# A hybrid transformer block on one core: numerators of the attention in two buffers, queries rotated in place, new instruction orders

### Which function is being tuned?

```python
def reference(x, w_qkv, w_o, wq, wk, wv, wo, gate_w, base_w, base_b, lora_A, lora_B):
    x = x + attn_a(layernorm(x), w_qkv, w_o)
    x = x + ffn(layernorm(x), gate_w, base_w, base_b, lora_A, lora_B)
    x = x + attn_b(layernorm(x), wq, wk, wv, wo)
    x = x + ffn(layernorm(x), gate_w, base_w, base_b, lora_A, lora_B)
    return x

def attn(x):                          # 32 query heads, 8 key heads, 16 wide, float32
    q, k, v = rope(x @ Wq), rope(x @ Wk), x @ Wv
    p = softmax(causal(q @ k.T / 4))
    return (p @ v) @ Wo

def ffn(x):                           # 8 experts, the best 2 of each row, rank 16
    w = softmax(top2(x @ gate_w.T))
    return x @ base_w.T + base_b + 2 * sum_e(w_e * (x @ A_e.T) @ B_e.T)
```

### What was edited?

The tile `ND` (numerators and broadcast totals of one half) and the numerators' part of `EF` give way to `Nu`, which has two buffers taken in turn by halves, and `De` for the broadcast totals. `oe` writes each value of the PSUM tile once (256 and 256 columns) where it wrote 512 and 256; for the last half it also writes `NL_`. It waits for `ol` of the half before the last one, not for that of the last. The totals are fetched with two DMAs, from `Nu` and from `EF`, and the DMA that fills the odd partitions of the numerators (`nd`) is a step of its own, behind these two. The first product of the rotation of the query chunks goes back into `Qf` from the second slot on (into `R` for the first slot only), waits for the swap that reads `Qf` and no longer for the spreading of the slot before; the sum goes into `Qf`, and `R` is written by `rl` alone. `Qf`'s next copy waits for `rl` (for the key chunk: `ra`), no longer for `rc`. The lists of all five engines and the numbers of the PSUM tiles are new.

```diff
-        EF = sb("EF", [P, 2, 2, 2, 128], F32)
-        ND = sb("ND", [P, 2, 2, 2, 128], F32)
+        EF = sb("EF", [P, 2, 2, 128], F32)
+        Nu = sb("Nu", [P, 2, 2, 2, 128], F32)
+        De = sb("De", [P, 512], F32)
...
+        def turned(s, b):
+            return Qf[:, chunks(b), :] if s else (R[:, 2 * b:2 * b + 2, :] if b < 2 else R[:, 5:6, :]).bitcast(F32)
...
         def rope_rc(e, w, s, b):
...
-            for gg in range(4):
-                w.wait_ge(S[f"st{gg}"], 48 * s)
-            e.tensor_tensor(roped(b).bitcast(F32), Qf[:, chunks(b), :], trigs(0, b),
-                            ALU.mult).then_inc(S[f"rc{b}"], 1)
+            w.wait_ge(S["sw0" if b < 2 else "sw2"], 32 * (s + 1) if s else 0)
+            e.tensor_tensor(turned(s, b), Qf[:, chunks(b), :], trigs(0, b), ALU.mult).then_inc(S[f"rc{b}"], 1)
...
-            e.tensor_tensor(r if b < 2 else q, r, q, ALU.add).then_inc(S[f"ra{b}"], 1)
+            e.tensor_tensor(Qf[:, chunks(b), :] if b < 2 else q, turned(s, b), q, ALU.add).then_inc(S[f"ra{b}"], 1)
...
         def normalise(e, w, h):
...
-            e.tensor_tensor(n, n, d, ALU.mult).then_inc(S["mu"], 1)
+            n = Nu[:, h % 2, :, :, :].rearrange("p q j t -> p (q j t)")
+            e.tensor_tensor(n, n, De[:, :], ALU.mult).then_inc(S["mu"], 1)
...
             def xc(h):
...
-                e.dma_start(Lc[:, :], EF[1:P:8, :, :, :, :].rearrange("p o q j t -> p (o q j t)")).then_inc(S["lc"], 16)
-                e.dma_start(ND[1:P:2, 0, :, :, :], EF[0:P:2, 1, :, :, :]).then_inc(S["xc"], 16)
+                for o, src in enumerate((Nu[1:P:8, h % 2, :, :, :], EF[1:P:8, :, :, :])):
+                    e.dma_start(Lc[64 * o:64 * o + 64, :], src.rearrange("p q j t -> p (q j t)")).then_inc(S["lc"], 16)
+
+            def nd(h):
+                w.wait_ge(S["lc"], 32 * (h + 1))
+                e.dma_start(Nu[1:P:2, h % 2, :, :, :], EF[0:P:2, :, :, :]).then_inc(S["xc"], 16)
...
             def qe(s, b, j):
...
-                w.wait_ge(S[f"rc{b}"], s)
+                w.wait_ge(S[f"rl{b}" if b < 2 else "ra2"], s)
...
             def oe(h, q, j):
...
-                else:
-                    w.wait_ge(S["ol"], h)
+                w.wait_ge(S["ol"], h - 1)
                 src = T[j][:, q, :].rearrange("p (j o t) -> p o j t", j=2, o=2)
-                copy(EF[:, :, q, :, :], src)
+                copy(EF[:, q, :, :], src[:, 1, :, :])
                 if h == LAST:
-                    copy(NL_[:, :, q, :, :], src).then_inc(S[f"oe{q}"], 1)
-                else:
-                    copy(ND[:, 0, q, :, :], src[:, 0, :, :]).then_inc(S[f"oe{q}"], 1)
+                    copy(NL_[:, :, q, :, :], src)
+                copy(Nu[:, h % 2, q, :, :], src[:, 0, :, :]).then_inc(S[f"oe{q}"], 1)
```

The start of the DMA queue's list, as one example of the new orders:

```diff
-            first(0); first(1); rows(1); const("iden"); load(0); load(1); load(2); load(3); const("trig")
+            first(0); first(1); const("iden"); rows(1); load(0); load(1); load(2); load(3); load(4); load(5)
```

More of the change, by code:

```diff
@@ L358, in _ @@
[L358 to L362, removed]
@@ L403, in _ @@
-            mr(63, 1); xc(30); rd(30); rr(30); xq(31, 0); xq(31, 1); store(11); store(12); store(13); store(14)
-            store(15)
+            first(0); first(1); const("iden"); rows(1); load(0); load(1); load(2); load(3); load(4); load(5)
+            const("minus"); load(6); load(7); load(12); rows(2); load(13); const("mask"); const("trig"); sw(0, 0)
+            load(14); sw(0, 2); rows(3); st(0, 0); st(0, 2); st(0, 1); load(15); load(16); st(1, 1); st(1, 0)
+            st(1, 2); sw(1, 2); sw(1, 0); st(2, 0); st(2, 1); st(3, 1); st(3, 0); st(2, 2); mr(0, 0); mr(0, 1)
@@ new lines, in _ @@
+            mr(1, 0); mr(1, 1); st(3, 2); load(8); rows(4); load(9); mr(2, 0); mr(2, 1); st(4, 0); st(4, 1); st(4, 2)
+            st(5, 2); st(5, 0); xc(0); mr(3, 0); mr(3, 1); st(6, 0); st(5, 1); sw(2, 2); rd(0); nd(0); st(6, 2)
+            st(6, 1); rr(0); st(7, 2); sw(2, 0); st(7, 0); mr(4, 0); mr(4, 1); xc(1); st(7, 1); mr(5, 0); mr(5, 1)
+            nd(1); rd(1); rr(1); mr(6, 0); mr(6, 1); mr(7, 0); st(8, 0); mr(7, 1); load(10); const("iota"); st(8, 2)
+            load(11); st(8, 1); sw(3, 2); st(9, 0); st(10, 0); const("bias"); xc(2); st(9, 1); st(10, 1); st(9, 2)
@@ new lines, in _ @@
+            B(19, 0, 3, ("m", 64)); qkvA(6, 0, 2, 2); A(21, 1, 1, ("fl", 7)); B(19, 1, 0, ("ml", 21))
+            qkvA(6, 0, 3, 2); B(19, 2, 3, ("ex", 58)); qkvA(6, 1, 0, 2); qkvA(6, 1, 1, 2)
+            front("f", 7, 0, ("ex", 59)); B(20, 0, 3, ("ex", 60)); qkvA(6, 1, 2, 2); qkvA(6, 1, 3, 2)
+            A(21, 2, 1, ("m", 65)); A(22, 0, 0, ("fl", 8)); PV(9, 3, ("ex", 61)); A(22, 1, 2, ("qe1", 7))
+            fA(3, 0, 0, 1, ("m", 66)); fA(3, 0, 1, 1); front("a", 14, 3, ("oe1", 10)); M2(21, 0, ("m", 67))
@@ new lines, in _ @@
+            M2(39, 2, ("fx", 16)); oM(8, 1, 0, 0); oM(8, 1, 1, 0); B(37, 2, 1, ("al", 24))
+            qkvB(11, 0, 0, 3, ("ml", 39)); qkvB(11, 0, 1, 3); qkvB(11, 0, 2, 3); oM(8, 1, 2, 0); oM(8, 1, 3, 0)
+            B(38, 0, 1, ("ex", 114)); B(38, 1, 2, ("ml", 40)); oM(8, 0, 2, 0); oM(8, 0, 3, 0)
+            B(38, 2, 1, ("ex", 115)); qkvB(11, 0, 3, 3); PV(18, 2, ("ex", 116)); A(40, 0, 0, ("ox", 18))
+            B(39, 0, 1, ("ex", 117)); qkvB(11, 1, 0, 3); A(40, 1, 2, ("oe1", 19)); qkvB(11, 1, 1, 3)
@@ new lines, in _ @@
+            qkvB(14, 1, 3, 3); A(52, 0, 1, ("ox", 24)); A(52, 1, 2, ("ex", 152)); A(52, 2, 0, ("ex", 153))
+            PV(24, 3, ("qe2", 15)); B(51, 0, 1, ("m", 157)); qkvA(14, 0, 0, 2, ("m", 158))
+            front("f", 22, 3, ("oe1", 25)); qkvA(14, 0, 1, 2); M2(52, 1, ("ex", 154)); B(51, 1, 0, ("m", 159))
+            qkvA(14, 0, 2, 2); qkvA(14, 0, 3, 2); A(53, 0, 1, ("ml", 53)); A(53, 1, 0, ("ex", 155))
+            B(51, 2, 3, ("fl", 23)); qkvA(14, 1, 0, 2); qkvA(14, 1, 1, 2); front("f", 23, 3, ("ex", 156))
@@ new lines, in _ @@
+            front("f", 30, 0, ("fl", 30)); fB(14, 1, 0, 2); fB(14, 1, 1, 2); fB(14, 1, 2, 2); fW(14, 1, ("ox", 32))
+            fB(14, 1, 3, 2); front("f", 31, 3, ("fg", 15)); fC(14, 1, 2); fC(14, 0, 2); fA(15, 0, 0, 1, ("ll", 15))
+            fA(15, 0, 1, 1); fA(15, 1, 0, 1); fA(15, 1, 1, 1); fB(15, 0, 0, 0, ("fl", 31)); fB(15, 0, 1, 0)
+            fB(15, 0, 2, 0); fB(15, 0, 3, 0); fB(15, 1, 0, 0); fB(15, 1, 1, 0); fW(15, 3, ("fl", 32)); fB(15, 1, 2, 0)
+            fB(15, 1, 3, 0); fC(15, 1, 0); fC(15, 0, 0)
@@ L887, in rh @@
                 if b < 2:
-                    copy(Rh[:, 2 * b:2 * b + 2, :], R[:, 2 * b:2 * b + 2, :].bitcast(F32)).then_inc(S[f"rh{b}"], 1)
+                    copy(Rh[:, 2 * b:2 * b + 2, :], Qf[:, 2 * b:2 * b + 2, :]).then_inc(S[f"rh{b}"], 1)
                 else:
@@ L911, in oe @@
                 w.wait_ge(S["xc"], 16 * h)
-                w.wait_ge(S["lc"], 16 * h)
+                w.wait_ge(S["lc"], 32 * h)
                 if h == LAST:
@@ L1083, in _ @@
+            high("f", 29, 0); fe(14, 3); norm("f", 30); gate_exp(14); gw(14); norm("f", 31); lora_high(14, 1)
+            high("f", 30, 0); high("f", 31, 3); fe(15, 1); gate_exp(15); gw(15); lora_high(15, 3)
         @block.vector
@@ L1274, in _ @@
-            mq(31, 1); lq(31, 0); lq(31, 1); low("f", 28, 2); low("f", 29, 0); ox(30, 3); stats("f", 30); ox(31, 3)
-            fE(14, 2); fG(14); stats("f", 31); gr(14); fx(26, 1); fx(27, 1); low("f", 30, 3); low("f", 31, 2)
-            lora_low(14, 1); fE(15, 3); fG(15); gr(15); lora_low(15, 1); fx(28, 0); fx(29, 0); fx(30, 2); fx(31, 2)
+            split_low_v(1); split_low_v(2); split_low_v(3); low("a", 2, 0); low("a", 3, 1); stats("a", 4)
+            stats("a", 5); rc(0, 0); rc(0, 1); rs_(0, 1); rc(0, 2); rs_(0, 0); ra(0, 0); ra(0, 1); rs_(0, 2); rl(0, 0)
@@ new lines, in _ @@
+            ra(0, 2); rl(0, 1); rl(0, 2); stats("a", 6); stats("a", 7); low("a", 4, 3); Am(0, 0, 1); Am(0, 1, 3)
+            Am(0, 2, 2); Am(1, 0, 1); Am(1, 1, 3); ml(0, 1); Am(1, 2, 2); low("a", 5, 0); ml(1, 3); Am(2, 0, 2)
+            Am(2, 1, 1); Am(2, 2, 3); Am(3, 0, 1); ml(2, 3); rl(1, 2); Am(3, 1, 0); Am(3, 2, 1); ml(3, 1); Am(4, 0, 0)
+            Am(4, 1, 3); rp(0); Am(4, 2, 0); Am(5, 0, 2); Am(5, 1, 0); ml(4, 3); Am(5, 2, 2); Am(6, 0, 0); Am(6, 1, 1)
+            low("a", 6, 0); ml(5, 3); Am(6, 2, 2); rp(1); low("a", 7, 3); Am(7, 0, 2); Am(7, 1, 0); Am(7, 2, 2)
@@ new lines, in _ @@
+            ml(6, 1); ml(7, 2); rl(2, 2); stats("a", 8); stats("a", 9); ox(0, 0); ox(1, 0); stats("f", 0)
+            stats("f", 1); Am(8, 0, 1); Am(8, 1, 0); Am(8, 2, 1); rp(2); ml(8, 2); low("f", 0, 0); low("f", 1, 1)
+            Am(9, 0, 2); Am(9, 1, 1); Am(9, 2, 3); Am(10, 0, 0); fE(0, 2); fG(0); Am(10, 1, 1); ml(9, 0); Am(10, 2, 3)
+            low("a", 8, 1); rp(3); ml(10, 3); gr(0); Am(11, 0, 0); Am(11, 1, 3); lora_low(0, 0); Am(11, 2, 0)
+            fx(0, 2); fx(1, 2); ml(11, 3); low("a", 9, 0); rl(3, 2); ox(2, 1); ox(3, 1); stats("f", 2); stats("f", 3)
@@ new lines, in _ @@
```

(60 more changed lines are left out.)

979 lines of the change are left out of this document (441 added, 538 removed).

### What did one profiled run look like?

How to read it: one execution, slowest core, us unless ns; L and a number is a source line. 1 busy time by engine, 2 the same in 40 slices (tenths; PEclk the granted TensorE clock), 3 DMA queues, 4 the chain that set the end, 5 groups by cost and what they waited for, 6 DMA issues and landing times.

```text
span 710.9 us, 20894 instructions
## 1 busy us (share of the span) xinstructions
PE 649.1 (91%) x7488; PEld 497.8 (70%) x7488; DVE 573.7 (81%) x2724; ACT 493.1 (69%) x943; POOL 504.0 (71%) x497
## 2 busy tenths in 40 slices
PE   4859799898999999999989999998999999978897
PEld 3847577586866878677766777876777777647475
DVE  6698879698987989788889879889978968789362
ACT  4857686668577876966858786778676776666741
POOL 1287776858696878988577995958589696844532
PEclk9958899999999999999999999999999999989999
DMA  6563454363435335452545536262454425242121
GB/s 245 154 173 87 138 128 119 90 164 92 127 117 149 109 115 154 142 127 71 142 121 151 157 91 162 90 160 70 117 143 137 122 57 125 72 103 73 45 91 61
DMA packets 50727, 85.17 MB, mean 120 GB/s; under 512 B 8320, under 2 KB 25344, under 8 KB 50624
## 3 DMA queue, kind: packets, MB, share of 16 engines
q1 hardware_dynamic: 50624, 83.84, 42.8%
HBM read 24.04 MB, written 10.42 MB: 48 GB/s over the span
## 4 chain that ended last, share of the span: by engine, by line
PE 34%; POOL 22%; DMA 10%; issue 10%; ACT 9%; DVE 9%; SPq 6%; POOLq 0%; DVEq 0%; ACTq 0%
PE T L418 18%; DMA QK<-R 6%; POOL PT L1299 5%; PE T L510 5%; DVE T L1126 5%; PE T L482 4%; PE T L496 3%; ACT PT L906 3%; POOL Qs L200 3%; PE T L419 2%; POOL ND L222 2%; POOL R L194 2%; POOL OL L230 2%; POOL R L213 2%; DMA sums<-Lc 2%
## 5 line engine op out<-in xcount | busy, mean ns | idle before, releaser
L1126 DVE CUSTOM_DVE_ANT_0 T<-T,mask 128x256 f32<-128x256 f32 (+1 forms) x1024 | 327.9, 390 | 29.2 <-PE T L482 27.8
L906 ACT ACTIVATE PT<-T 128x1024 f32<-128x1024 f32 x192 | 189.1, 1021 | 27.8 <-PE T L496 26.9
L1299 POOL TENSOR_SCALAR_AFFINE_SELECT PT<-PT 128x1024 f32<-128x1024 f32 x128 | 138.6, 1102 | 24.3 <-ACT PT L906 24.3
L1126 DVE DVE_READ_ACCUMULATOR2_ANT nm<- 128x1 f32 x1024 | 140.8, 138 | 0.0
L418 PE MATMUL T<-XH,WQh 64*128 64x256 f32 x384 | 114.1, 297 | 2.9 <-DVE WQl L149 2.4
L419 PE MATMUL T<-XH,WQh 64*128 64x256 f32 x384 | 114.1, 297 | 0.0
L482 PE MATMUL T<-QK 64*128 64x256 f32 (+1 forms) x1024 | 96.7, 295 | 16.7 <-DMA QK<-R 12.1
L482 PEld LDWEIGHTS T<-QK 64*128 64x128 f32 x1024 | 80.1, 197 | 42.3 <-DMA QK<-R 19.6
L418 PE MATMUL T<-XH,WQl 64*128 64x256 f32 x384 | 108.3, 282 | 0.0
L419 PE MATMUL T<-XH,WQl 64*128 64x256 f32 x384 | 108.3, 282 | 0.0
L418 PE MATMUL T<-XL,WQh 64*128 64x256 f32 x384 | 108.2, 282 | 0.0
(11 more groups left out here) (140 smaller groups left out, 2437.8 us busy)
## 6 DMA issues: line engine op xcount, KB each, us to landing
QK<-Rh SPq DMA_DIRECT2D x64, 256.0 KB, 3.7
QK<-R SPq DMA_DIRECT2D x64, 160.0 KB, 3.0
Qs<-Qf SPq DMA_DIRECT2D x32, 256.0 KB, 2.8
ND<-sums SPq DMA_DIRECT2D x62, 128.0 KB, 2.6
QK<-R SPq DMA_DIRECT2D x64, 64.0 KB, 2.8
mid<-X SPq DMA_DIRECT2D x8, 512.0 KB, 3.1
X<-mid SPq DMA_DIRECT2D x8, 512.0 KB, 4.1
ND<-EF SPq DMA_DIRECT2D x31, 128.0 KB, 2.0
```

What stands on the lines that cost most here:

```text
L906: e.activation(PT[:, 2 * (k % RING):2 * (k % RING) + 2, :], T[j][:, :, :], ACT.Exp, scale=0.25).then_inc(S["ex"], 1)
L1126: ins = e.tensor_tensor_reduce(t, t, mask[:, 256 - n:256], 1.0, LOWEST, ALU.add, ALU.max, nm[:, p % 2, 0, 8 * a + 2 * g + q:8 * a + 2 * g ...
L1299: e.affine_select(out=blk, in_=blk, compare_op=ALU.is_ge, fill=0.0, base=0, pattern=[[0, 8], [1, 128]], channel_multiplier=-1).then_inc(S[ ...
```

### How fast was the old version?

| | before |
|---|---|
| median of 3 runs | 708.77 us |
| the profiled execution's own time | 712.64 us |
| its span | 710.9 us |
| PE busy | 649.1 us (91%) |
| DVE busy | 573.7 us (81%) |
| POOL busy | 504.0 us (71%) |
| ACT busy | 493.1 us (69%) |
| mean granted TensorE clock | 0.966 |

### What was expected?

TensorE was taken to bound the kernel nearly everywhere. Terms of 1 us (identity), 2 us (head and first slots), 2 us (middle) and 2 us (end) sum to 7 us off 708.8, about 702; predicted 702.5 us, range 694 to 710 us.

### Faster or slower?

Faster: a run takes 1.3% less time than it did.

The kernel after the change takes 700.73 us (median of 4 runs, 697.77 to 704.18); the kernel before, run beside it on the same chip, takes 710.14 us (707.68 to 714.46). The ratio is 0.9868, with a 95% interval of 0.983 to 0.9906: 9.4 us, or 1.3%, faster. The profiled execution took 700.57 us, its span is 698.8 us.

A forecast was written before the change was run, and what follows sets the result against it.

The forecast's parts named there:

- TensorE bounds the kernel: Nearly everywhere but the loose ends: TensorE's 649 us of work stay, only part of its 62 us idle can be won.
- the identity's earlier fetch: At the start, identity sent ahead of 512 KB of rows: perhaps 1 us back of the first transposes' 6.8 us wait.
- the rest of the head and the first slots: Rest of the head and first slots, where the other engines' chains set the pace: 2 us won.
- The middle: Middle of the kernel, where some 3 us of each 100 are idle: about 2 us won in all.
- The end, the last 71 us: Last 71 us, where exponentials, normalisation and output projection follow each other in the chain: 2 us won.
- the case that the lists do not fit: PSUM tiles free in another order, one us lost in each of eight later slots: 714 us; slower by over 0.5%: 0.11.
- Shorter ScalarE and GpSimd chains: In the middle, shorter chains on these two engines leave fewer holes, the reason given for about 2 us won there.
- ScalarE's copies: ScalarE writes 256 columns instead of 512, 64 times: 597 less 384 ns each, 13.6 us in all.
- 10.0 us wait for the low parts: ScalarE's wait for GpSimd's low parts, 10.0 us, should nearly vanish with the second buffer of numerators.
- The added DMA issues: 31 more DMAs stand against the gains; the later odd-partition fetch should hide behind the totals' way through DRAM.
- GpSimd's wait for the spreading: GpSimd's wait for the spreading DMA before the rotation, 13.4 us, should nearly vanish.

### Why was the prediction right, and where its sum was not?

The prediction was 702.5 us, 694 to 710 us, with 0.62 for faster; the kernel takes 700.73 us. The total and the direction were right. Of what it rests on, some held and some did not, so part of the agreement is luck.

**TensorE bounds the kernel, so only its idle time can be won, at most 62 us.** Right in the main. Its idle time in the profiled execution fell from 61.8 to 54.3 us, 7.5 us. What the prediction did not count is that its busy time, which it held fixed at 649 us, fell as well, from 649.1 to 644.5 us for the same 7488 matmuls. The mean granted clock rose from 0.966 to 0.972, but that is not the reason for most of it: 3.5 of the 4.6 us fell away in slots 3 to 12, where the clock was 1.00 in both. The cause stays open. A profile shows one execution, and how much of this is in the medians is not known: the two profiled executions lie 12.1 us apart, the medians 9.4 us.

**The start gives 1 us for the identity's earlier fetch and 2 us for the rest of the head and the first slots.** The 1 us was wrong by the trace. The wait of 6.8 us that the trace put down to the identity ended together with another: the first transposes also need `xn`, the normalised rows. In the kernel before, the first weight load for them waited for `xn` until 6.73 us, and they started at 6.76 us; in the kernel after they start at 7.06 us, waiting for `xn`. With the identity put back behind the rows they start at 6.65 us, and the kernel took 700.76 us, against 700.73 us. Up to the end of slot 0 nothing is won: idle 21.1 us before, 21.3 us after. The gain begins in slots 1 and 2, with 3.8 us of idle time, so the 3 us for head and first slots together came out near, in another place.

**The middle gives 2 us.** Too high and too simple. Over slots 3 to 8 idle time fell by 4.8 us, and over slots 9 to 12 it rose by 4.3 us, so 0.5 us is left of two larger terms.

**The end, the last 71 us, gives 2 us.** Low: in the last 71 us of each span idle time fell from 11.1 to 7.6 us, 3.5 us, of which 2.3 us lie behind the last `PV` matmul. By stages idle time fell by 7.5 us in all where 7 us were forecast, since the end and the first slots made up for the middle and the identity. The 714 us that the prediction gave for the case that the lists do not fit does not follow from its terms: 8 us for eight slots make 716.8 us of 708.8, and 709.8 us of 701.8.

**Shorter ScalarE and GpSimd chains leave fewer holes.** The runs do not bear this out, and it is the reason that the prediction gave for the gain in the middle. ScalarE's copies became 13.3 us shorter, as forecast, and its 10.0 us wait for the low parts went, but neither gave a gain on the old lists: the new buffers, the narrow copy and the split fetch there took 714.59 us against 709.32 us, slower. On the new lists, with a third of the saved copying given back to ScalarE (4.4 us more busy time), the kernel took 701.17 us against 700.73 us; what the other two thirds are worth there was not tried. GpSimd's chain did not become shorter at all: it was busy 504.0 us before and 505.7 us after. The added DMA issues, which the prediction named and put at nothing, are enough to explain the slower time on the old lists: with nothing changed but the fetch split in two, the kernel before took 717.61 us against 709.74 us.

**GpSimd's wait for the spreading should nearly vanish.** It was traded for another. The first product of the rotation no longer waits 13.4 us for the spreading, but 14.2 us for the swap, and the second product waits 22.2 us for the swap where it waited 4.7 us. On the old lists, where the first product stood ahead of the swap's landing, the rotation in place alone cost 50 us (759.60 us), and still 20 us with the products moved behind.

**The main cause of the measured outcome** is the new lists, on the two freedoms that the new buffers give them. With all of the buffers and none of the lists the kernel took 764.12 us, and 732.83 us with the first products of the rotation moved behind the swap; with the lists it takes 700.73 us. And the lists cannot use the old buffers: with one buffer of numerators and steps moved until they ran through they took 858.24 us, ScalarE waiting 102.6 us for the low parts of the half before, and with the old rotation 785.06 to 822.93 us, GpSimd waiting 69.5 to 101.1 us for the spreading. So the gain of 9.4 us is not a sum of a share of the buffers and a share of the lists. Where it shows on TensorE is known in part: in slots 1 to 8 the scores waited 0.6 us for the spreading where they waited 4.5 us, which is 3.9 of the 8.6 us of idle time won there. Which of the new positions in the lists bring this was not tried, and neither was whether some of them would help without the new buffers.

The prediction named as the way to a slower kernel that fixed lists may not fit the chip. The runs show how large this force is: lists and buffers that were not made for each other cost 5 to 150 us over the kernel before, and this change escaped it by bringing lists that fit. In the split fetch on the old lists, with one more issue per half on the one queue, TensorE's weight loads for the scores waited 25.0 us for the spreading, which goes out on the same queue, instead of 19.6 us before. With the new buffers on the old lists, and as many issues, they waited 18.7 us, so this wait is not the only way in which the issues cost time. The Trainium skill's page "DMA: Bandwidth & Descriptors", in the section "Anatomy of one DMA — SWDGE (gpsimd) path", says that a semaphore wait of a DMA happens on the issuing sequencer before it is dispatched. The section is about DMAs issued by GpSimd; these are issued by SyncE, and the trace of the kernel before agrees in that the waits stand on the issuing queue, as in this line, the queue's wait for ScalarE's copy of the numerators:

```profile
SPq L46 <- ACT ND L847: 68.8, 27, 7.3
```

### What carries over to other kernels?

In a kernel whose engines run fixed, interleaved lists, a second buffer is first of all a permission to reorder: here it was no gain on the old order and cost 5 to 55 us there. Price it by what a new order can do with it, and time both. Before counting a wait as time to be won, look for a second wait that ends with it. Compare two traces of such kernels at the same point of the work, not at the same microsecond: here a 100 us window showed a loss where the stages showed a gain of 12 us overall.

### What was not expected of the hardware?

One DMA issue per half more, with the same bytes, 31 issues of about 0.59 us each on the one DMA queue, cost 7.5 us on one set of lists (ratio 1.0105) and nothing that could be seen on another (698.82 us without and 700.73 us with them, ratios 0.9866 and 0.9868).

TensorE's mean granted clock was lowest in the kernels that let it wait most, but it did not follow the amount of idle time alone: 0.972 at 54 us of idle time, 0.966 at 62 us, still 0.965 at 78 us (all the buffers on the old lists, first products moved late), 0.944 at 104 us (the same, not moved), and 0.887 at 185 us in the slowest one, whose span was 853.2 us. There TensorE was busy 668.3 us for the same matmuls, against 644.5 us.

In the two kernels compared here TensorE's busy time also differed by 3.5 us over ten slots in which the clock was 1.00 in both. A copy of 128 columns took ScalarE 278 ns in the mean, but two in a row made it busy for only some 440 ns (28.2 us for 64 pairs), so splitting a copy in two gives back less work than two durations.
